# Routing weights spread over partitions by DMA, Silu and Relu written back into PSUM

**Profile.** One profiled execution on the slowest core, in us unless ns is written; L12 is line 12 of the kernel. 1 busy time (PEld: TensorE's weight loads), 2 busy tenths in 40 slices (PEclk: granted clock), 3 DMA queues, 4 the chain that ended last, 5 costly groups with the idle time before them and its releaser, 6 DMA issues.

```text
span 815.5 us, 12167 instructions
## 1 busy us (share of the span) xinstructions
PE 716.7 (88%) x4018; PEld 468.4 (57%) x4018; DVE 617.5 (76%) x1441; ACT 532.1 (65%) x834; POOL 381.1 (47%) x394
## 2 busy tenths in 40 slices
PE   3989899888887799999778999989799899997877
PEld 2767678555564467777556777753333333333666
DVE  6887886665656667877777679989988868886784
ACT  5355457747565566565636676777788867877675
POOL 5727755521513145554229977754333325521330
PEclk9989999958788699999969999999999989999999
DMA  4200000100001000000001000000000000000001
GB/s 141 82 13 18 14 16 14 43 27 15 27 15 34 1 2 1 1 1 1 0 2 39 1 2 0 1 1 0 1 1 1 1 1 0 1 1 1 2 0 53
DMA packets 9614, 11.67 MB, mean 14 GB/s; under 512 B 720, under 2 KB 5712, under 8 KB 9552
## 3 DMA queue, kind: packets, MB, share of 16 engines
q1 hardware_dynamic: 9552, 10.89, 4.6%
HBM read 9.84 MB, written 1.05 MB: 13 GB/s over the span
## 4 chain that ended last, share of the span: by engine, by line
PE 49%; DVE 21%; POOL 12%; ACT 9%; issue 8%; DMA 0%; DVEq 0%; ACTq 0%; POOLq 0%
POOL rbuf L1109 3%; PE y_bank L767 3%; PE up_banks L1417 3%; PE gate_banks L767 2%; PE gate_banks L769 2%; POOL WL L2350 2%; PE y_bank L769 2%; PE gate_banks L768 2%; PE y_bank L768 2%; PE gate_banks L1404 2%; PE up_banks L767 2%; PE up_banks L769 2%; DVE B L1929 2%; PE up_banks L768 2%; DVE B L1927 2%
## 5 line engine op out<-in xcount | busy, mean ns | idle before, releaser
L1109 POOL TENSOR_TENSOR rbuf<-B,rbuf 128x512 fp32r<-128x512 f32 x96 | 124.4, 1298 | 82.0 <-ACT rbuf L1025 81.3
L1066 DVE TENSOR_TENSOR B<-B,up_banks 128x512 f32<-128x512 f32 x68 | 46.5, 684 | 39.1 <-PE up_banks L769 23.1
L923 ACT ACTIVATE B<-gate_banks 128x512 f32<-128x512 f32 x68 | 40.6, 599 | 54.3 <-PE gate_banks L769 53.1
L1082 DVE TENSOR_TENSOR B<-B,spread_bank 128x512 f32<-128x512 f32 x96 | 64.8, 680 | 12.5 <-issue 4.8
L1025 ACT ACTIVATE rbuf<-B 128x512 fp32r<-128x512 f32 x100 | 62.5, 625 | 12.4 <-DVE B L1082 9.4
L767 PE MATMUL gate_banks<-XH,WH 128*128 128x512 f32 x152 | 67.3, 443 | 0.0
L769 PE MATMUL gate_banks<-XH,WL 128*128 128x512 f32 x152 | 62.5, 411 | 0.0
L768 PE MATMUL gate_banks<-XL,WH 128*128 128x512 f32 x152 | 62.2, 410 | 0.0
L508 POOL TENSOR_SCALAR small<-small 128x4 f32<-128x4 f32 x32 | 8.1, 252 | 110.7 <-DVE small L398 110.3
L927 ACT ACTIVATE B<-gate_banks,WR 128x512 f32<-128x512 f32 x64 | 43.9, 688 | 24.2 <-PE gate_banks L769 23.6
L1939 ACT ACTIVATE B<-B,VEC 128x1024 f32<-128x1024 f32 x48 | 54.9, 1143 | 0.0
(11 more groups left out here) (381 smaller groups left out, 2179.2 us busy)
## 6 DMA issues: line engine op xcount, KB each, us to landing
STG<-in_w_split SPq DMA_DIRECT2D x27, 256.0 KB, 2.7
X<-in_x SPq DMA_DIRECT2D x4, 256.0 KB, 4.7
out<-X SPq DMA_DIRECT2D x4, 256.0 KB, 2.3
WR<-in_w_raw SPq DMA_DIRECT2D x1, 524.5 KB, 4.2
STG<-in_w_exact SPq DMA_DIRECT2D x2, 256.0 KB, 2.8
STG<-in_w_split SPq DMA_DIRECT2D x5, 64.0 KB, 1.9
STG<-in_w_split SPq DMA_DIRECT2D x1, 192.0 KB, 2.3
STG<-in_w_split SPq DMA_DIRECT2D x1, 128.0 KB, 2.1
```

The lines of the kernel that those rows point to most:

```text
L923: nc.scalar.activation(act_out(f, n), G[n % 2][:, :], ACT.Silu).then_inc(act_done, 1)
L1066: nc.vector.tensor_tensor(MO[n % 2], AO[n % 2], U[n % 2][:, :], ALU.mult).then_inc(mul_done, 1)
L1082: nc.vector.tensor_tensor(hidden(f, n), src, spread_bank(f, c, b), ALU.mult).then_inc(h_ready, 1)
L1109: e_.tensor_tensor(lo, hidden(f, n), hi.bitcast(F32), ALU.subtract).then_inc(hl_ready, 1)
```

**Old kernel.**

| | before |
|---|---|
| median of 2 runs | 821.31 us (814.07 and 828.55) |
| profiled execution: its time, its span | 817.28 us, 815.5 us |
| granted TensorE clock, mean | 0.933 |
| TensorE busy | 716.7 us (88%), 4,018 matmuls |
| VectorE busy | 617.5 us (76%) |
| ScalarE busy | 532.1 us (65%) |
| GpSimd busy | 381.1 us (47%) |
| packets of the queue that SyncE issues | 9,552, 10.89 MB, 4.6% of 16 engines' span |

**Reference program.**

```python
# layer 0 (16 experts, hidden 64, top 4); layer 1 is alike, with top 2 and a shared expert that has no weight
g = jnp.einsum('th,ehi->tei', x, w1)
u = jnp.einsum('th,ehi->tei', x, w3)
act = jax.nn.silu(g) * u
expert_out = jnp.einsum('tei,eih->teh', act, w2)
out = jnp.einsum('teh,te->th', expert_out, scores)
# layer 2 (8 experts, hidden 256, top 2)
h = jax.nn.relu(jnp.einsum('nd,edh->enh', xf, W1) + b1[:, None, :])
y = jnp.einsum('enh,ehd->end', h, W2) + b2[:, None, :]
out = jnp.einsum('end,ne->nd', y, comb)
```

**Change tried.** The rows of weights are copied to SBUF (`SCX`), and for each selection matmul of before two DMAs copy one row of it each to 64 partitions of one of three buffers (`SPB`), 96 pairs in all. VectorE multiplies U with that buffer, and then with G, into which ScalarE has written Silu or Relu in place. FFN2 has four G banks instead of two, one of them the former bank of the spread weights. The queue of SyncE issues the new transfers and the weights' pieces in one fixed order. The selection matrices are no longer loaded. The diff, cut to its core:

```diff
@@ -159,7 +161,8 @@
         XL = sb("XL", [P, T + 2 * PAD], F32R)
         WH = sb("WH", [P, NSPLIT], F32R)
         WL = sb("WL", [P, NSPLIT], F32R)
-        WE = sb("WE", [P, NEXACT], F32R)
+        SCX = sb("SCX", [P, CH])
+        SPX = sb("SPX", [P, CH])
         WR = sb("WR", [P, NRAW])
         STG = sb("STG", [P, STAGES, PIECE])
...
@@ -280,7 +284,7 @@
         first_full = sem("first_full")
         second_full = sem("second_full")
         mul_done = sem("mul_done")
-        spread_full = sem("spread_full")
+        spread_loaded = [sem(f"spread_loaded{k}") for k in range(3)]
         act_done = sem("act_done")
         h_ready = sem("h_ready")
         hh_ready = sem("hh_ready")
@@ -490,6 +494,9 @@
                 chain(i)
                 for k in parts:
                     i = nc.vector.tensor_tensor(cut_(sc2, k, 1), src_(k), cut_(sc2, k, 0), ALU.subtract)
+                whole = SC2[:, :, 2 * NH:3 * NH].rearrange("p t (e d) -> p t e d", d=D_)
+                for k in parts:
+                    i = nc.vector.tensor_copy(whole[:, k, :, 0] if D_ == 1 else whole[:, k.start, :, :], src_(k))
                 i.then_inc(weights_tok, 1)
 
         def front_pool(g, chain, n, c, pos):
@@ -553,6 +560,10 @@
                     nc.scalar.activation(re, re, ACT.Exp).then_inc(scored, 1)
             if pos == 10:
                 a.wait_ge(weights_t, r + 1)
+                for g_ in range(max(8 * r - 3, 0), 8 * r):
+                    a.wait_ge(spread_loaded[g_ % 3], 32 * (g_ // 3 + 1))
+                rows = slice(2 * NH, 3 * NH)
+                nc.scalar.activation(SCX[rows, :], R[rows, :], ACT.Copy).then_inc(weights_row, 1)
                 nc.scalar.activation(SCT[:, bass.ds(c % 2 * CH, CH)], R[:, :], ACT.Copy)\
                     .then_inc(weights_sb, 1)
...
@@ -812,22 +823,31 @@
 
 
 
-        AO = [buf[0], buf[1]]
         MO = [buf[2], buf[3]]
         HO = [buf[4], buf[5], buf[6]]
         MADE_H, MADE_L = (w_[:, _end - 2 * CH:_end] for w_ in (WH, WL))
-        AO4, HO4 = [buf[k] for k in range(4)], [buf[4 + k] for k in range(4)]
+        HO4 = [buf[4 + k] for k in range(4)]
         HI4 = [rbuf[0][:, :], rbuf[1][:, :], MADE_H[:, 0:CH], MADE_H[:, CH:2 * CH]]
         LO4 = [rbuf[2][:, :], rbuf[3][:, :], MADE_L[:, 0:CH], MADE_L[:, CH:2 * CH]]
-        SP2, Y2 = [SP[:, :], U[1]], [Y[:, :], U[0]]
+        G4, Y2 = [G[0], G[1], SP[:, :], U[1]], [Y[:, :], U[0]]
+        SPB = [buf[0], buf[1], SPX[:, :]]
 
         def deep_of(f):
 
             return f is FFN2
 
-        def act_out(f, n):
-
-            return AO4[n % 4] if deep_of(f) else AO[n % 2]
+        def first_bank(f, n):
+
+            return G4[n % 4] if deep_of(f) else G[n % 2]
+
+        def spread_no(f, c, b):
+
+            return f.spread0 + f.spread * c + b // f.spread_every
+
+        def spread_wait(eng, f, c, b):
+            g_ = spread_no(f, c, b)
+            eng.wait_ge(spread_loaded[g_ % 3], 32 * (g_ // 3 + 1))
+            return SPB[g_ % 3]
 
         def hidden(f, n):
...
@@ -896,15 +912,19 @@
             for name in [f.up, f.gate, f.down]:
                 if name:
                     pe.wait_ge(piece_ready, READY_AT[name])
-            pe.wait_ge(piece_ready, READY_AT["sel16"])
             if f.experts == 8:
                 pe.wait_ge(piece_ready, READY_AT["b2_2"])
 
         def ffn_first(pe, f, c, b):
             n = block_no(f, c, b)
-            if in_stage(f, c, b, 2):
-                pe.wait_ge(act_done, n - 1)
-            mm3(G[n % 2][:, :], wh(f.up, b * P), (chunk(XH, c, PAD), chunk(XL, c, PAD)), True, True)\
+            if deep_of(f):
+                if in_stage(f, c, b, 4):
+                    pe.wait_ge(h_ready, n - 3)
+                elif b >= 2:
+                    body_start(pe, f.tail, 0)
+            elif in_stage(f, c, b, 2):
+                pe.wait_ge(h_ready, n - 1)
+            mm3(first_bank(f, n)[:, :], wh(f.up, b * P), (chunk(XH, c, PAD), chunk(XL, c, PAD)), True, True)\
                 .then_inc(first_full, 1)
 
         def ffn_second(pe, f, c, b):
@@ -917,15 +937,14 @@
         def ffn_activate(a, f, c, b):
             n = block_no(f, c, b)
             a.wait_ge(first_full, n + 1)
-            if f.gate:
-                if in_stage(f, c, b, 2):
-                    a.wait_ge(mul_done, n - 1)
-                nc.scalar.activation(act_out(f, n), G[n % 2][:, :], ACT.Silu).then_inc(act_done, 1)
+            bank_ = first_bank(f, n)[:, :]
+            if b == f.plain_block:
+                a.wait_ge(h_ready, n - 1)
+                nc.scalar.activation(MO[n % 2], bank_, ACT.Silu).then_inc(act_done, 1)
+            elif f.gate:
+                nc.scalar.activation(bank_, bank_, ACT.Silu).then_inc(act_done, 1)
             else:
-                if in_stage(f, c, b, 4):
-                    a.wait_ge(h_ready, n - 3)
-                nc.scalar.activation(act_out(f, n), G[n % 2][:, :], ACT.Relu, bias=raw("b1_2", b, 1))\
-                    .then_inc(act_done, 1)
+                nc.scalar.activation(bank_, bank_, ACT.Relu, bias=raw("b1_2", b, 1)).then_inc(act_done, 1)
 
         def taken_early(f, c, b):
 
@@ -948,22 +967,6 @@
                     ffn_second(pe, f, c, b)
 
 
-            def spread(c, b):
-                if b == f.plain_block or b % f.spread_every:
-                    return
-                n = block_no(f, c, b)
-                if b == 0:
-                    pe.wait_ge(weights_sb, f.router0 + c + 1)
-                if deep_of(f) and in_stage(f, c, b, 4):
-                    pe.wait_ge(h_ready, n - 2)
-                elif deep_of(f):
-                    body_start(pe, f.tail, 0)
-                elif in_stage(f, c, b, 1):
-                    pe.wait_ge(h_ready, n)
-                o = EXACT_AT["sel16"][0] + b // f.spread_every * P
-                nc.tensor.matmul(spread_bank(f, c, b), WE[:, o:o + P], SCT[:, bass.ds(c % 2 * CH, CH)],
-                                 start=True, stop=True).then_inc(spread_full, 1)
-
             def down(c, b):
                 n = block_no(f, c, b)
                 dst = sum_bank(f, c)
...
@@ -974,6 +977,7 @@
                         pe.wait_ge(yt_ready, count(f.tail, c - 1))
                     if f.experts == 8:
 
+                        pe.wait_ge(weights_sb, f.router0 + c + 1)
                         s = SCT[:, bass.ds(c % 2 * CH, CH)]
                         bh, bl = wh("b2_2")
                         nc.tensor.matmul(dst, bh, s, start=True, stop=False)
...
@@ -1059,40 +1061,39 @@
             def gate(c, b):
 
                 n = block_no(f, c, b)
-                v.wait_ge(act_done, n + 1)
                 v.wait_ge(second_full, n + 1)
                 if in_stage(f, c, b, 2):
                     v.wait_ge(h_ready, n - 1)
-                nc.vector.tensor_tensor(MO[n % 2], AO[n % 2], U[n % 2][:, :], ALU.mult).then_inc(mul_done, 1)
+                if b == f.plain_block:
+                    v.wait_ge(act_done, n + 1)
+                    other = MO[n % 2]
+                else:
+                    other = spread_wait(v, f, c, b)
+                nc.vector.tensor_tensor(MO[n % 2], other, U[n % 2][:, :], ALU.mult).then_inc(mul_done, 1)
 
             def weigh(c, b):
 
                 n = block_no(f, c, b)
-                v.wait_ge(mul_done if f.gate else act_done, n + 1)
+                v.wait_ge(act_done, n + 1)
+                if f.gate:
+                    v.wait_ge(mul_done, n + 1)
                 if deep_of(f):
                     if in_stage(f, c, b, 4):
                         v.wait_ge(hl_ready, n - 3)
                 elif in_stage(f, c, b, 3):
                     v.wait_ge(hl_ready, n - 2)
-                src = MO[n % 2] if f.gate else act_out(f, n)
                 if b == f.plain_block:
-                    nc.vector.tensor_copy(hidden(f, n), src).then_inc(h_ready, 1)
+                    nc.vector.tensor_copy(hidden(f, n), MO[n % 2]).then_inc(h_ready, 1)
                 else:
-                    v.wait_ge(spread_full, f.spread0 + f.spread * c + b // f.spread_every + 1)
-                    nc.vector.tensor_tensor(hidden(f, n), src, spread_bank(f, c, b), ALU.mult).then_inc(h_ready, 1)
+                    other = MO[n % 2] if f.gate else spread_wait(v, f, c, b)
+                    nc.vector.tensor_tensor(hidden(f, n), other, first_bank(f, n)[:, :], ALU.mult).then_inc(h_ready, 1)
 
             for b in range(f.blocks):
                 if f is FFN0 and (c, b) == (0, 1):
                     centre_weights(v, chain)
                 if f.gate:
-                    late = lagged(f, c, b, 1)
-                    if len(late) > 1:
-                        weigh(*late.pop(0))
                     gate(c, b)
-                    for at_ in late:
-                        weigh(*at_)
-                else:
-                    weigh(c, b)
+                weigh(c, b)
                 if (c, b) == (NC - 1, f.blocks - 1):
                     for k in (2, 1):
...
@@ -2443,6 +2428,63 @@
```

(92 more changed lines are left out.)

**Outcome.** The edit cost 65.8% of the run time.

| | before | after |
|---|---|---|
| median | 821.72 us (10 runs, 814.07 to 828.55) | 1,362.37 us (11 runs, 1,347.94 to 1,368.73) |
| ratio to before, 95% interval | | 1.658 (1.649 to 1.666) |
| profiled span | 815.5 us | 1,358.9 us |
| TensorE busy, matmuls | 716.7 us, 4,018 | 857.7 us, 3,922 |
| mean granted clock | 0.933 | 0.757 |

The kernel became 66% slower. Its page gives, for the queue that SyncE feeds, packets, MB and the share of the 16 DMA engines' time, and for the DMA issues the median time from issue to landing.

What follows compares the result with a forecast made beforehand. DMA reads of one partition were taken to bound the three routed stages: 96 pairs x 10 us = 960 us in place of 297, so 817 - 297 + 960 = 1,480 us, range 795 to 1,560 us.

Steps and rivals of the forecast that it cites:

- The main cause: Routed stages: packets all reading one partition or its neighbour are served slowly, so DMA bounds the stages, 960 us for 297.
- The price of a pair: Routed stages: one pair of transfers, 128 packets of 2 KB, was estimated at 10 us with overheads overlapped.
- a bound of 14 us: Pair of transfers in the routed stages: 128 x 0.11 us if the source serves one packet at a time.
- 297 us: Length of the three routed stages before the change, TensorE busy 281 us of it; replaced by 960 us in the sum.
- The form of the limit: Source of the spread transfers: one packet served at a time, 0.11 us for 2 KB.
- The 22 us for the selection matmuls: Routed stages: dropping 96 selection matmuls at 0.22 us each was worth 22 us, GpSimd keeping part in the last stage.
- the case that reads of one partition go in parallel: Spread transfers: 22 us fall away, some 10 us return at chunk starts and on GpSimd, 805 us in all.
- TensorE sets the pace, so its work is time: Three routed stages: TensorE, busy 281 of 297 us and hardly waiting, sets the pace, so the selection matmuls are worth 22 us.
- Silu and Relu written into PSUM: Silu and Relu into PSUM were said to move no work between engines; no time was put on them.

**Why the prediction was right, and where its steps were off.**

The forecast was 1,480 us, against 1,362 us measured.

**The main cause was named beforehand and is shown.** The step was that many packets read from one partition are served slowly, and that DMA then bounds the routed stages. Each of the 96 pairs of transfers that replace the selection matmuls copies two rows, each read 64 times from one partition. With that source the kernel took 1,362 us; with the same transfers reading 64 different partitions it took 841 us. The read therefore costs about 521 of the 541 us. The bytes alone would not have done it: the same number was moved in both.

**The price of a pair was near by choice more than by evidence.** The prediction estimated 10 us a pair, below a bound of 14 us for packets served one after the other, because overheads might overlap; no row stood behind that step down, and with 14 us its sum would have been 1,864 us. The three stages took 865 us in place of the 960 us of the forecast, 9.0 us a pair. Most of the time about 27 GB/s were moved, which makes 9.5 to 9.7 us a pair, with rises to 51 to 66 GB/s between. The stages were also cut too short in the kernel before, at 297 us; at the marks used for the changed kernel they are 335 us. With the measured terms, 817 - 335 + 865 is 1,347 us. The rest, about 15 us, lies between the stages: the stretch of attention scores, for instance, took 139.6 us at a granted clock of 0.67 in place of 131.5 us at 0.75.

**The form of the limit was wrong.** The step took the bound from one packet at a time at the source, 0.11 us for 2 KB. The source moved 64 packets of 2 KB in 4.77 us, 0.075 us for one. What is scarce is a way out that neighbouring partitions share: with 16 reads each of partitions 32 to 35 the kernel took 1,539 us, and of partitions 32, 36, 40 and 44 860 us (one run each). The Trainium skill, "SBUF — State Buffer", Door 1, lets eight partitions share a port (0 to 3 with 32 to 35, 4 to 7 with 36 to 39) and gives about 27 GB/s for one. The trace agrees: 131,072 bytes in 4.77 us are 27.5 GB/s, most slices of 1.5 us read 25 to 31 GB/s, and a step of four partitions lifts the limit. The same table puts the two rows of every pair on the same port, for the rows lie from partition 32 on and every pair begins at an even one.

**The 22 us for the selection matmuls were not there to be had.** For the case that reads of one partition go in parallel, the prediction took 22 us off for the 96 selection matmuls and gave 10 back at chunk starts and on GpSimd, for 805 us. With 64 source partitions, which come near that case, the kernel took 841 us. With the waits for the first transfer of most chunks gone too it took 831 us, still 1.021 of the kernel before. In the three stages of that last run TensorE was busy 294.8 of 344.2 us, against 310.2 of 335.0 us before: its work fell by 15 us and its idle time grew by 25. Its waits in that run and in the kernel before, over the whole span:

```profile
PE y_bank L776 <- POOL rbuf L1108: 20.1, 17, 2.6
...
PE route_bank L771 <- DVE SC L499: 11.6, 7, 3.9
```

```profile
PE y_bank L767 <- POOL rbuf L1109: 6.1, 6, 2.1
...
PE spread_bank L964 <- DVE B L1082: 5.5, 8, 1.4
PE route_bank L762 <- DVE SC L492: 5.4, 3, 3.6
```

TensorE now waits 14 us more for the low parts that GpSimd makes, and 6 us more for VectorE's routing; the 5.5 us of waits before the selection matmuls are gone. The granted clock of the layer 1 stage also fell from 1.00 to 0.96. So the path through the other engines was hardly shorter than TensorE's own work, and the step "TensorE sets the pace, so its work is time" failed although it was busy for 95% of the stages. The change also gives VectorE work: 24 copies of about 0.17 us that end the routing and for which TensorE's next matmul waits, and in the three stages VectorE was busy for 272.0 us in that run against 259.2 us before. Which link of that path binds, and what part the new copies and the new order on VectorE have in it, was not tried and stays open.

**Silu and Relu written into PSUM were rightly left out of the sum.** Silu takes 582 ns in place of 599, 1 us over the 64 of them.

**What to carry to other kernels.**

Before a row is spread over partitions by DMA, divide the bytes read from it, copies and all, by the rate of one source port (27.5 GB/s here) and compare with the pace of the blocks: 9.5 us against 2.6 us was decisive. More buffers would not change that division (no run tried it). A high share of busy DMA engines beside few GB/s was the sign of it here, 0.85 beside 36 GB/s; a source spread over partitions four apart brought the kernel from 1,539 to 860 us. Matmuls taken from a nearly full TensorE are time only as far as the next engines can follow: here 96 of them were worth nothing even with the transfers repaired.

**What the runs showed of the hardware.**

- Issuing a spread transfer held SyncE's queue for 4.7 to 4.8 us at the median while the source was one partition, and an unrelated weight piece among them took 4.77 us (0.33 us at the median). With 64 source partitions the same issues took 0.6 us. So the transfers in front hold the queue, and an innocent load behind them shows a long issue as well.
- The DMA engines read as 0.82 to 0.85 busy while they moved 30 to 36 GB/s; with 64 source partitions a share of 0.37 moved 83 GB/s. For the same packets the busy share of the span was 55.3% of 1,359 us against 17.9% of 839 us, so the time in which a packet is held up counts as busy.
- Reads of partitions 32 to 35 moved 23 to 27 GB/s in most slices of 1.5 us, and reads of 32, 36, 40 and 44 about 100 GB/s, with the same number of DMA engines.
- A source given as 4 partitions times 16 copies kept about 4 of 16 DMA engines busy (share 0.24), where 1 partition times 64 copies kept nearly all (0.85). The Trainium skill, "DMA: Bandwidth & Descriptors", Why a DMA increments its semaphore by 16 and not by 1, takes as the number of engines the largest one up to 16 that divides the slowest dimension that is not one, of source and destination alike, which would be 4 and 16 here. The trace agrees with its 0.24 and 0.85.
- In the first stage TensorE's granted clock was 0.63 of full speed after the change, a mean between its levels of 1.2 and 2.4 GHz, where from 60 to 330 us it waited 17 times for VectorE, up to 9.1 us at a time; its 395 matmuls show 139 us busy, against 94 us for 425 before.
